# Projections and single-head attentions of a two-layer decoder: fp32 operands in place of two fp16 halves

## Chip, cores, metric

One NeuronCore of a Trainium2 chip runs the whole program. The metric is the device time of one execution in microseconds, a median over runs. TensorE multiplies (PE in the rows, its weight loads PEld), VectorE is DVE, ScalarE is ACT, GpSimd is POOL, and SyncE (SP) issues most DMAs. Inputs lie in device memory in fp32 and the result goes back there.

## What is computed

x and a context are [32, 64, 128]. Two decoder layers, each with self-attention, cross-attention and a feed-forward part, and a layer norm behind every sum:

```python
x = ln(x + L0_attn(x))            # 16 heads, causal, "shaped": beta*att + alpha*Id - gamma*MC, values are x
x = ln(x + L0_xattn(x, ctx, ctx)) # 16 heads with biases
x = ln(x + L0_ffn(x))             # ternary weights, 8-bit activations, depthwise conv, silu
x = ln(x + L1_attn(x))            # one head of 128, rotary
x = ln(x + L1_xattn(x, ctx, ctx)) # 16 heads with biases
x = ln(x + L1_ffn(x))             # one head of 128 with biases, then 8 experts, all weighted by a softmax gate
```

## The kernel before

The 2048 tokens go in 4 chunks of 512. A chunk is two streams of 256 tokens (`STREAMS`), each of two tiles of 128 (`TS`); the same step is issued for stream 0 and then for stream 1. `chunk_block` holds one chunk through everything but the eight experts. The experts of the chunk before are spread over the block of the next: `PLACES` says how many steps of them each engine takes at each named place, so every engine's order is one list in which steps of both chunks alternate. `build` runs `prologue`, a first `chunk_block` (without expert steps; it splits the experts' weights there), a loop of three, and `experts_block` for the last chunk alone. Between blocks all engines meet at a barrier and the semaphores are cleared.

A value in fp32 is kept as two fp16 halves: ScalarE copies a PSUM bank into the high half (`hi`, L977 without and L979 with a bias), VectorE subtracts it from the bank for the low half (`lo`, L1166 and L1168; `lo_of`, L1178, where the source is in SBUF). `SPLITS` numbers these pairs and `lo_done` counts them. TensorE multiplies with `mm3` (its matmuls are all issued at L671): high x high, high x low, low x high. So it is done in

- the projections: `project` with 256 columns (keys k0, k1, k2, rotary rq, rqs, rk, rks, and fq, fk), `project_queries` with four groups of 256 columns for the three attentions over many heads, `project_tiles` with 128 columns for each tile (rv, ro, o1, o2, fv, fo), and `values` with 64 columns;
- the two attentions with one head: `single_head_scores` (L782), `single_head_attend`, `single_head_out`.

Transposes (`transpose_tiles`, L703, and the probabilities at L736), the mean over a prefix (`mc`, L816) and the product with b2 (L1636) take fp32 operands already. The inner part of the attentions over many heads (`scores`, `transpose_probs`, `attend`), the convolution and the experts have fp16 operands of their own.

The order around it: TensorE projects keys and values first, then the queries; ScalarE masks the query groups (`mask_queries`, L992), VectorE stacks them (`stack_queries`, L1188 and L1191). SP sends the keys to memory and reads them back in another arrangement (`stack_keys`, L636 and L640). `normalise` (L1290) ends each layer norm, and GpSimd computes its reciprocal root (L1539). Behind the second exponential of the last attention SP issues the loads of the next chunk (`load`, L1888 and following), waits for all of them, and stores the chunk before (L1903). The loaded xT and cT land in `pr`, which the attentions use later, so they are split at the block's start (L1051, L1052, L1178). The weights of the projections are loaded into `hh` by the prologue and split from there (L428, L429, L507).

Of the kernel before, what the change touches and what calls it, by code (L numbers as in the profile page):

```python
# [83 lines left out]
SPLITS = ["x", "c", "k0", "k1", "k2", "x1", "o1", "xq", "x3", "sq0", "sk0", "sv0", "sp0",  # L84
          "so0", "x4", "o2", "x5", "sq1", "sk1", "sv1", "sp1", "so1", "x6"]
# [7 lines left out]
def split(name):  # L93

    return SPLITS.index(name) + 1

# [38 lines left out]
def allocate(nc, ctx):  # L135
# [16 lines left out]
    k.wp = sb("wp", [P, 2, len(WEIGHTS) * P], F16)  # L152
    k.wq = sb("wq", [P, 2, ATTENTIONS * G * P], F16)
# [30 lines left out]
    k.xh = sb("xh", [P, 2, CT], F16)  # L184
    k.ch = sb("ch", [P, 2, CT], F16)
    k.qh = sb("qh", [P, 2, CT], F16)
    k.kh = sb("kh", [P, 2, CT], F16)
    k.kh1 = sb("kh1", [P, 2, CT], F16)
    k.oh = sb("oh", [P, 2, CT], F16)
# [101 lines left out]
    k.lo_done = sems("lo_done")  # L291
    k.values_hi = sems("values_hi")
# [45 lines left out]
    assert k.last_sem.num - k.first_sem.num == 135  # L338
# [5 lines left out]
def shared_buffers(nc, k):  # L344
# [3 lines left out]
    k.vh, k.pth = k.kh1, k.oh  # L348
# [7 lines left out]
    k.ra, k.rb, k.rc = ([t[:, s, 1, a:a + ST] for s in STREAMS] for t, a in ((k.pr, 0), (k.pr, ST), (k.sx, 0)))  # L356
    k.xT, k.cT = k.ra, k.rb
# [7 lines left out]
def named_parts(k):  # L365
# [13 lines left out]
    def w(name):  # L379
        i = WEIGHTS.index(name)  # L380
        return k.wp[:, 0, i * P:(i + 1) * P], k.wp[:, 1, i * P:(i + 1) * P]
# [5 lines left out]
def prologue(nc, k, ins):  # L387

    with ExitStack() as ctx:

        nwp, nwq = len(WEIGHTS) * P, ATTENTIONS * G * P
        st = k.hh_f32
        st_wp, st_wq, st_wg = st[:, 0:nwp], st[:, nwp:nwp + nwq], st[:, nwp + nwq:nwp + nwq + EXPERTS]
# [7 lines left out]
        with nc.Block() as block:  # L401
# [12 lines left out]
            def _(act):  # L414
# [3 lines left out]
                act.dma_start(st_wp, ins["wp"]).then_inc(k.w_in, 16)  # L418
                act.dma_start(st_wq, ins["wq"]).then_inc(k.w_in, 16)
# [8 lines left out]
                nc.scalar.copy(k.wp[:, 0, :], st_wp).then_inc(k.w_hi, 1)  # L428
                nc.scalar.copy(k.wq[:, 0, :], st_wq).then_inc(k.w_hi, 1)  # L429
# [32 lines left out]
            def _(dve):  # L462
# [96 lines left out]
def chunk_block(nc, k, ins, chunk, out=None, before=None):  # L559
# [49 lines left out]
    def split_of(name, s):  # L609
# [4 lines left out]
            "x1": (G_, k.xh, None), "o1": (G_, k.oh, "v1"), "xq": (G_, k.xqh[:, 1], None),  # L614
# [7 lines left out]
    with nc.Block() as block:  # L622

        @block.sync
        def _(sp):
# [24 lines left out]
            for s in STREAMS:  # L650
                sp.wait_ge(k.s_exp[s], 2)
                sp.wait_ge(k.lo_done[s], split("sv1"))
# [1367 lines left out]
```

## Time and profile before

| | us |
|---|---|
| median of 3 runs | 867.32 (865.83 to 871.14) |
| span of the profiled execution | 863.8 |
| VectorE busy | 641.0 |
| TensorE busy (matmuls) | 600.1 |
| ScalarE busy | 457.2 |
| GpSimd busy | 274.2 |

The span runs from the first to the last instruction of one execution. No device time of that execution is given beside it; the median of the timed runs lies 3.5 us above its span. Busy times are of instructions that an engine executes, not of its waits. The mean granted clock of TensorE was 0.828 of 2.4 GHz; it stands at either 1.2 or 2.4 GHz.

### The profile page before, as it was taken

To read this page: it belongs to the slowest core of one execution; us is meant where nothing else is said; L and a number is where in the kernel's file an instruction comes from. 1 tells how busy PE (TensorE), PEld (TensorE's weight loads), DVE (VectorE), ACT (ScalarE), POOL (GpSimd) and SP (SyncE) were. 2 spreads that over 40 slices of the span, in tenths; PEclk is the share of its full clock that TensorE was granted. 3 is DMA by queue.
4 is the path that set the end of the run, shared out by engine and by line. 5 is a ranking of instruction groups with operands and counts; after the bars stand their busy time and mean duration, and the time that the engine had idled before them with its cause. 6 is when DMAs were issued, how large, how long until landed. Compare 5 with 4: busy or idle time off the path is not lost. (4 is left out here: it accounts for less than half of the span.)

```text
span 863.8 us, 14332 instructions
## 1 busy us (share of the span) xinstructions
PE 600.1 (69%) x5090; PEld 339.6 (39%) x5090; DVE 641.0 (74%) x1604; ACT 457.2 (53%) x927; POOL 274.2 (32%) x265
## 2 busy tenths in 40 slices
PE   0365754574788787784788787784788788785994
PEld 0333523353454334353454334353454334453331
DVE  6887866685897757785797757785797857786795
ACT  2463623352776555562776555562776555562551
POOL 6323041101232424332133424332133424331374
PEclk9976666666898898895798898895798898895898
DMA  8324000002301000002301000002301000002000
GB/s 249 113 84 134 13 1 0 2 2 61 87 28 35 2 1 1 1 2 74 88 27 36 2 1 1 1 2 74 88 26 37 2 1 1 1 2 73 1 1 12
DMA packets 42001, 29.47 MB, mean 34 GB/s; under 512 B 3577, under 2 KB 40449, under 8 KB 41538
## 3 DMA queue, kind: packets, MB, share of 16 engines
q1 hardware_dynamic: 41042, 25.97, 10.4%
q10 hardware_dynamic: 880, 2.50, 0.9%
q8 instruction: 44, 0.72, 0.4%
q14 instruction: 35, 0.29, 0.1%
HBM read 21.11 MB, written 7.34 MB: 33 GB/s over the span
## 5 line engine op out<-in xcount | busy, mean ns | idle before, releaser
L1856 POOL TENSOR_TENSOR hh<-r,hh 128x512 f16<-128x512 f32 x104 | 120.9, 1164 | 315.6 <-ACT hh L1733 303.1
L1730 ACT ACTIVATE r<-pZ,cols 128x512 f32<-128x512 f32 x102 | 70.4, 690 | 58.9 <-PE pZ L1619 54.8
L1013 ACT ACTIVATE pr<-sx 128x512 f32<-128x512 f32 x96 | 57.0, 633 | 31.0 <-DVE sx L1213 31.0
L1205 DVE TENSOR_REDUCE mx<-pS 128x8 f32<-128x512 f32 x96 | 62.4, 685 | 9.4 <-PE pS L725 9.0
L1539 POOL TENSOR_TENSOR rstd<-ve,half 128x2 f32<-128x2 f32 x40 | 28.8, 723 | 118.1 <-DVE ve L1282 117.2
L736 PE MATMUL pT<-consts,pr 128*128 128x128 f32 x384 | 58.6, 294 | 11.0 <-DVE pt L1221 9.7
L703 PE MATMUL pG<-consts,x 128*128 128x128 f32 x80 | 24.4, 410 | 57.4 <-DVE x L1290 53.2
L1221 DVE TENSOR_TENSOR pt<-pT,pt 128x512 f16<-128x512 f32 x96 | 61.9, 682 | 0.5 <-ACT pt L1006 0.4
L1213 DVE TENSOR_TENSOR sx<-pS,mx 128x512 f32<-128x512 f32 x96 | 61.4, 681 | 0.0
L1733 ACT CAST hh<-r 128x512 f16<-128x512 f32 x96 | 59.4, 618 | 3.1
L1006 ACT CAST pt<-pT 128x512 f16<-128x512 f32 x96 | 52.4, 585 | 11.9 <-PE pT L736 11.7
L736 PEld LDWEIGHTS pT<-consts,pr 128*128 128x128 f32 x384 | 44.4, 149 | 26.4 <-ACT pr L1013 17.7
L725 PE MATMUL pS<-ks,qs 128*64 128x256 f16 x384 | 41.0, 309 | 19.4 <-DVE qs L1191 15.3
L1617 PE MATMUL pY<-hh,w2e 128*128 128x512 f16 x112 | 46.8, 418 | 9.1 <-DVE ym L1800 8.6
L1863 POOL TENSOR_TENSOR acc<-acc,ym 128x512 f32<-128x512 f32 x32 | 43.2, 1350 | 30.1 <-DVE ym L1800 30.1
L1290 DVE TENSOR_SCALAR x<-z,mv,rstd 128x128 f32<-128x128 f32 x80 | 40.8, 551 | 12.3 <-POOL rstd L1539 12.1
L1617 PE MATMUL pZ<-x6h,w1e 128*128 128x512 f16 x107 | 44.7, 418 | 6.7 <-ACT r L1730 3.2
L977 ACT CAST xh<-pG 128x256 f16<-128x256 f32 x32 | 11.9, 372 | 68.0 <-PE pG L703 68.0
L1618 PE MATMUL pY<-hh,w2e 128*128 128x512 f16 x112 | 46.3, 413 | 0.0
L1619 PE MATMUL pY<-hh,w2e 128*128 128x512 f16 x112 | 46.2, 413 | 0.0
L752 PE MATMUL pG<-vb,pt 128*64 128x36 f16 x768 | 43.6, 193 | 2.6 <-DVE pt L1221 2.4
L1619 PE MATMUL pZ<-x6h,w1e 128*128 128x512 f16 x107 | 44.6, 417 | 0.0
(247 smaller groups left out, 1538.9 us busy)
## 6 DMA issues: line engine op xcount, KB each, us to landing
k_scratch<-kh SPq DMA_DIRECT2D x48, 128.0 KB, 2.0
ks<-k_scratch SPq DMA_DIRECT2D x96, 64.0 KB, 2.0
sx<-in_x SPq DMA_DIRECT2D x20, 128.0 KB, 2.9
hh<-in_w1e SPq DMA_DIRECT2D x1, 2048.0 KB, 8.2
hh<-in_w2e SPq DMA_DIRECT2D x1, 2048.0 KB, 8.7
pr<-in_xT SPq DMA_DIRECT2D x10, 128.0 KB, 2.4
pr<-in_cT SPq DMA_DIRECT2D x10, 128.0 KB, 2.5
x<-in_x SPq DMA_DIRECT2D x5, 256.0 KB, 3.1
```

The costliest lines, as they stand in the source:

```text
L736: last = nc.tensor.transpose(bank_t(s)[:, p * P:(p + 1) * P], k.pr[:, s, n % 2, p * P:(p + 1) * P], ident)
L1006: nc.scalar.copy(k.pt[:, s, n % 2, 0, :], bank_t(s)).then_inc(k.probs_hi[s], 1)
L1013: nc.scalar.activation(k.pr[:, s, n % 2, :], k.sx[:, s, n % 2, :], ACT.Exp, scale=scale_mha).then_inc(k.exps[s], 1)
L1205: V.tensor_reduce(k.mx[:, s, n % 2, :], bank_s(s).rearrange("p (h s) -> p h s", s=S), AX_X, ALU.max).then_inc(k.row_max[s], 1)
L1213: V.tensor_tensor(k.sx[:, s, n % 2, :].rearrange("p (h s) -> p h s", s=S), bank_s(s).rearrange("p (h s) -> p h s", s=S), k.mx[:, s, n % 2, ...
L1221: V.tensor_tensor(k.pt[:, s, n % 2, 1, :], bank_t(s), k.pt[:, s, n % 2, 0, :], ALU.subtract).then_inc(k.probs_lo[s], 1)
L1617: nc.tensor.matmul(o, a[0], b[0], start=start, stop=False)
L1618: nc.tensor.matmul(o, a[0], b[1], start=False, stop=False)
L1619: return nc.tensor.matmul(o, a[1], b[0], start=False, stop=stop)
L1730: nc.scalar.activation(bufs[b % len(bufs)], banks[n % len(banks)], ACT.Relu, bias=col).then_inc(k.up_read, 1)
L1733: nc.scalar.copy(k.hh[:, e % 2, j, 0, :], bufs[b % len(bufs)]).then_inc(k.h_hi, 1)
L1856: Q.tensor_tensor(k.hh[:, e % 2, j, 1, :], bufs[b % len(bufs)], k.hh[:, e % 2, j, 0, :], ALU.subtract).then_inc(k.h_lo, 1)
```

## The change

The weights of the projections stay fp32 (`wp`, `wq`, loaded straight to their place). xT and cT get buffers of their own in fp32 and are loaded there. Where a bank was split in two halves for one of these products, ScalarE copies it whole in fp32 (`copy`), VectorE does nothing, and TensorE waits for that copy (`copy_done`); its three fp16 matmuls become one with fp32 operands. k0, k1, k2, xq and x6 are still split. The rotary sums and the biased values of the last attention are written by VectorE in fp32 right where TensorE reads them. `kT` and `vT` share memory with `kh` and `kh1`, hence the waits on `stack_k1` and `stack_k2`.

```diff
-SPLITS = ["x", "c", "k0", "k1", "k2", "x1", "o1", "xq", "x3", "sq0", "sk0", "sv0", "sp0",
-          "so0", "x4", "o2", "x5", "sq1", "sk1", "sv1", "sp1", "so1", "x6"]
+SPLITS = ["k0", "k1", "k2", "xq", "x6"]
+
+COPIES = ["x1", "o1", "x3", "sv0", "sp0", "so0", "x4", "o2", "x5", "sq1", "sk1", "sp1", "so1"]
...
-    k.wp = sb("wp", [P, 2, len(WEIGHTS) * P], F16)
-    k.wq = sb("wq", [P, 2, ATTENTIONS * G * P], F16)
+    k.wp = sb("wp", [P, len(WEIGHTS) * P])
+    k.wq = sb("wq", [P, ATTENTIONS * G * P])
...
-                nc.scalar.copy(k.wp[:, 0, :], st_wp).then_inc(k.w_hi, 1)
-                nc.scalar.copy(k.wq[:, 0, :], st_wq).then_inc(k.w_hi, 1)
...
-                for n, (full, hl) in enumerate(((st_wp, k.wp), (st_wq, k.wq), (st_wg, k.wg))):
-                    dve.wait_ge(k.w_hi, n + 1)
-                    step(V.tensor_tensor(hl[:, 1, :], full, hl[:, 0, :], ALU.subtract))
+                dve.wait_ge(k.w_hi, 1)
+                step(V.tensor_tensor(k.wg[:, 1, :], st_wg, k.wg[:, 0, :], ALU.subtract))
...
             def project(w, src, bank, s):
-                mm3(bank, k.w(w), hl(src, s)).then_inc(k.bank_filled[s], 1)
+                mm(bank, k.w(w), part(src, s), True, True).then_inc(k.bank_filled[s], 1)
...
-                    last = mm3(stacked_bank(s, g), (k.wq[:, 0, cols], k.wq[:, 1, cols]), hl(k.xh, s))
+                    last = mm(stacked_bank(s, g), k.wq[:, cols], part(k.xT, s), True, True)
...
-                    last = mm3(tiles(bank)[:, i, :], hl(src, s, i), w)
+                    last = mm(tiles(bank)[:, i, :], part(src, s, i), w, True, True)
...
-                        last = mm3(bank[S * h:S * h + S, b * S:(b + 1) * S], (k.ch[:, 0, tok], k.ch[:, 1, tok]), wv)
+                        last = mm(bank[S * h:S * h + S, b * S:(b + 1) * S], k.cT[:, tok], wv, True, True)
...
-                    for a, b in ((0, 0), (0, 1), (1, 0)):
-                        last = nc.tensor.matmul(tiles(bank)[:, i, :], q[a], key[b], start=False, stop=(a == 1),
-                                                skip_group_check=True)
+                    last = nc.tensor.matmul(tiles(bank)[:, i, :], part(k.qT, s, i), part(k.kT, s, i),
+                                            start=False, stop=True, skip_group_check=True)
...
             for s in STREAMS:
-                pe.wait_ge(k.lo_done[s], split("x"))
-                project("k0", k.xh, bank_s(s)[:, 0:ST], s)
-                pe.wait_ge(k.lo_done[s], split("c"))
-                project("k1", k.ch, bank_t(s)[:, 0:ST], s)
+                project("k0", k.xT, bank_s(s)[:, 0:ST], s)
+                project("k1", k.cT, bank_t(s)[:, 0:ST], s)
...
+            def copy(name, s):
+
+                bank, dst, bias = copy_of(name, s)
+                act.wait_ge(k.bank_filled[s], filled(name))
+                if bias is None:
+                    i = nc.scalar.copy(dst, bank)
+                else:
+                    i = nc.scalar.activation(dst, bank, ACT.Identity, bias=k.col(bias))
+                i.then_inc(k.copy_done[s], 1)
...
             for s in STREAMS:
-                act.wait_ge(k.rope_done[s], 1)
-                nc.scalar.copy(k.qh[:, 0, s * ST:(s + 1) * ST], k.rc[s]).then_inc(k.hi_done[s], 1)
             experts("rope", 1)
             for s in STREAMS:
-                act.wait_ge(k.rope_done[s], 2)
-                act.wait_ge(k.stack_k2[s], 64)
-                nc.scalar.copy(k.kh[:, 0, s * ST:(s + 1) * ST], k.rc[s]).then_inc(k.hi_done[s], 1)
-                hi("sv0", s)
+                act.wait_ge(k.stack_k1[s], 64)
+            for s in STREAMS:
+                copy("sv0", s)
...
                     dve.wait_ge(k.rope_a[s], 2 * n + 2)
-                    if n:
-                        dve.wait_ge(k.lo_done[s], split("sq0"))
-                    V.tensor_tensor(k.rc[s], k.ra[s], k.rb[s], ALU.add).then_inc(k.rope_done[s], 1)
-                for s in STREAMS:
-                    dve.wait_ge(k.rope_done[s], n + 1)
-                    lo_of((k.qh, k.kh)[n], k.rc[s], ("sq0", "sk0")[n], s)
+                    V.tensor_tensor(toks((k.qT, k.kT)[n][:], s), k.ra[s], k.rb[s], ALU.add).then_inc(k.rope_done[s], 1)
...
-            lo_both("sv0")
```

`lo_both` goes from VectorE's list in the same way for x1, o1, x3, sp0, so0, x4, o2, x5, sp1 and so1, and `lo` or `lo_of` for x, c, sq1, sk1 and sv1.

## Rows read from the trace of the kernel before

**Rows 1.** The page, part 1: busy time, share of the span, instructions.
```profile
PE 600.1 (69%) x5090; PEld 339.6 (39%) x5090; DVE 641.0 (74%) x1604; ACT 457.2 (53%) x927; POOL 274.2 (32%) x265
```

**Rows 2.** Table by stretches: length, busy time (instructions) per engine, clock, DMA, GB/s.
```profile
core 0: us, PE busy (x) PEld busy (x) DVE busy (x) ACT busy (x) POOL busy (x), PEclk, DMA share, GB/s
...
430.00:449.00 19.00, 18.28 (x225) 11.17 (x224) 17.73 (x39) 15.87 (x32) 4.74 (x5) 1.00 0.12 34
...
540.00:555.00 15.00, 10.19 (x69) 6.17 (x67) 9.31 (x31) 7.37 (x17) 6.40 (x8) 0.77 0.01 1
```

**Rows 3.** Groups by line and shape, VectorE: count | busy us, mean ns | idle before.
```profile
L1166 DVE TENSOR_TENSOR xh<-pG,xh 128x256 f16<-128x256 f32 x32 | 13.4, 420 | 10.7 <-ACT xh L977 10.7
```

**Rows 4.** Timeline, TensorE: start us, us, what, count; rows of both clock levels.
```profile
88.45 1.97 PE L736 MATMUL pT<-consts,pr 128*128 128x128 f32 x8
...
415.36 1.81 PE L671 MATMUL pG<-wp,ch 128*64 128x64 f16 x96
...
417.54 1.06 PE L671 MATMUL pS<-x,consts 128*128 128x128 f32 x8
419.44 0.82 PE L671 MATMUL pS<-xh,wq 128*128 128x256 f16 x6 [0.84 <-DVE om L1348]
...
422.15 1.12 PE L1636 MATMUL pY<-gT,b 8*128 8x512 f32 x2
...
541.02 0.83 PE L671 MATMUL pG<-oh,kh 128*128 128x128 f16 x12
```

**Rows 5.** Timeline of the prologue's end, VectorE and GpSimd.
```profile
27.10 3.26 DVE L507 TENSOR_TENSOR wp<-hh,wp 128x2176 f16<-128x2176 f32 x1
30.40 1.76 DVE L507 TENSOR_TENSOR wq<-hh,wq 128x1536 f16<-128x1536 f32 x1
32.19 0.17 DVE L507 TENSOR_TENSOR wg<-hh,wg 128x8 f16<-128x8 f32 x1
...
23.90 4.18 POOL L459 TENSOR_TENSOR w1c<-x,w1c 128x512 f16<-128x512 f32 x3
```

**Rows 6.** Timeline of the first block's start, SP's issues and TensorE.
```profile
41.85 1.76 SPq L640 DMA_DIRECT2D ks<-k_scratch  x4
...
49.52 0.59 PE L671 MATMUL pS<-causalb,identb 128*128 128x512 bf16 x1 [2.70 <-issue]
```

**Rows 7.** Timeline of a loop block's start, TensorE and ScalarE.
```profile
412.69 0.82 PE L671 MATMUL pS<-xh,wp 128*128 128x256 f16 x3 [1.75 <-DVE xh L1178]
...
415.47 0.47 ACT L979 ACTIVATE kh<-pT,cols 128x256 f16<-128x256 f32 x1 [0.27 <-PE pT L671]
```

**Rows 8.** Timeline at the queries of x1 and of x4, TensorE and VectorE.
```profile
459.80 0.92 PE L671 MATMUL pS<-xh,wq 128*128 128x256 f16 x6
...
549.02 1.49 PE L671 MATMUL pS<-xh,wq 128*128 128x256 f16 x6
550.30 1.49 PE L671 MATMUL pT<-xh,wq 128*128 128x256 f16 x6
...
552.89 0.88 DVE L1191 SCALAR_TENSOR_TENSOR qs<-pS,cols,pt 128x256 f16<-128x256 f32 x2 [2.79 <-ACT pt L992]
```

**Rows 9.** Timeline at o1, TensorE.
```profile
485.46 0.90 PE L671 MATMUL pT<-wp,oh 128*128 128x128 f16 x12 [1.07 <-DVE oh L1168]
```

**Rows 10.** Timeline from the rotary sums to the first scores, VectorE and TensorE.
```profile
528.50 1.44 DVE L1483 TENSOR_TENSOR sx<-pr 128x256 f32<-128x256 f32 x2
530.15 0.76 DVE L1178 TENSOR_TENSOR qh<-sx,qh 128x256 f16<-128x256 f32 x2 [0.21 <-ACT qh L1119]
...
534.51 0.28 PE L671 MATMUL pS<-blockb,identb 128*128 128x256 bf16 x1 [3.26 <-DVE kh L1178]
```

**Rows 11.** Timeline at the second attention with one head, VectorE.
```profile
587.30 0.75 DVE L1304 TENSOR_REDUCE sm<-pS 128x2 f32<-128x256 f32 x2
```

**Rows 12.** Timeline at the end of two blocks, SP's issues.
```profile
394.97 0.39 SPq L1888 DMA_DIRECT2D pr<-in_xT  x1
...
589.52 0.37 SPq L1888 DMA_DIRECT2D pr<-in_xT  x1
...
597.67 0.42 SPq L1903 DMA_DIRECT2D out<-xr  x1
```

**Rows 13.** Groups by line and shape, weight loads: count | busy us, mean ns | idle before.
```profile
L671 PEld LDWEIGHTS pS<-xh,wq 128*128 128x128 f16 x144 | 17.8, 125 | 11.1 <-issue 5.9
...
L671 PEld LDWEIGHTS pS<-x,consts 128*128 128x128 f32 x32 | 3.9, 192 | 0.1
```

More of the change, by code:

```diff
@@ L347, in shared_buffers @@
     k.vb = [k.vb0, k.vb1, k.vb2]
-    k.vh, k.pth = k.kh1, k.oh
+    k.kT, k.vT = (t[:].rearrange("p l t -> p (l t)").bitcast(F32) for t in (k.kh, k.kh1))
+    k.pT_probs = k.oT
     k.hh_f32 = k.hh[:].rearrange("p q b l t -> p (q b l t)").bitcast(F32)
@@ L613, in split_of, with copy_of @@
             "k0": (S_, k.kh, None), "k1": (T_, k.kh1, "k1"), "k2": (T_, k.kh, "k2"),
-            "x1": (G_, k.xh, None), "o1": (G_, k.oh, "v1"), "xq": (G_, k.xqh[:, 1], None),
-            "x3": (G_, k.xh, None), "sv0": (G_, k.vh, None), "sp0": (T_, k.pth, None), "so0": (G_, k.oh, None),
-            "x4": (G_, k.xh, None), "o2": (G_, k.oh, "v2"), "x5": (G_, k.xh, None),
-            "sq1": (S_, k.qh, "fq"), "sk1": (T_, k.kh, "fk"), "sp1": (T_, k.pth, None), "so1": (G_, k.oh, None),
-            "x6": (G_, k.x6h, None),
+            "xq": (G_, k.xqh[:, 1], None), "x6": (G_, k.x6h, None),
         }[name]
         return bank, dst[:, 0, s * ST:(s + 1) * ST], dst[:, 1, s * ST:(s + 1) * ST], bias
+    def copy_of(name, s):
+        S_, T_, G_ = bank_s(s)[:, 0:ST], bank_t(s)[:, 0:ST], bank_g(s)[:, 0:ST]
+        bank, dst, bias = {
+            "x1": (G_, k.xT, None), "o1": (G_, k.oT, "v1"), "x3": (G_, k.xT, None), "sv0": (G_, k.vT, None),
+            "sp0": (T_, k.pT_probs, None), "so0": (G_, k.oT, None), "x4": (G_, k.xT, None), "o2": (G_, k.oT, "v2"),
+            "x5": (G_, k.xT, None), "sq1": (S_, k.qT, "fq"), "sk1": (T_, k.kT, "fk"), "sp1": (T_, k.pT_probs, None),
+            "so1": (G_, k.oT, None),
+        }[name]
+        return bank, toks(dst[:], s), bias
     with nc.Block() as block:
@@ L651, in _ @@
                 sp.wait_ge(k.s_exp[s], 2)
-                sp.wait_ge(k.lo_done[s], split("sv1"))
+                sp.wait_ge(k.v_biased[s], 1)
             load(sp, k, ins, (chunk + 1) % NCHUNK, k.loaded)
@@ L980, in hi, with copy_both @@
                 i.then_inc(k.hi_done[s], 1)
+            def copy(name, s):
[3 more added lines that the diff above has]
+                    i = nc.scalar.copy(dst, bank)
+                else:
+                    i = nc.scalar.activation(dst, bank, ACT.Identity, bias=k.col(bias))
+                i.then_inc(k.copy_done[s], 1)
+            def copy_both(name):
+                for s in STREAMS:
+                    copy(name, s)
             def hi_both(name):
@@ L1133, in _ @@
             multi_head(2)
-            hi_both("o2")
+            copy_both("o2")
             experts("o2")
             experts("ln4")
-            hi_both("x5")
+            copy_both("x5")
             experts("x5")
             for s in STREAMS:
-                hi("sq1", s)
-                hi("sk1", s)
-                act.wait_ge(k.v_biased[s], 1)
-                nc.scalar.copy(k.vh[:, 0, s * ST:(s + 1) * ST], k.ra[s]).then_inc(k.hi_done[s], 1)
+                copy("sq1", s)
+                copy("sk1", s)
             single_head(1)
@@ L1334, in _ @@
             experts("start")
-            for s in STREAMS:
-                lo_of(k.xh, k.xT[s], "x", s)
-                lo_of(k.ch, k.cT[s], "c", s)
             for s in STREAMS:
@@ L1508, in _ @@
             experts("ln4")
-            lo_both("x5")
             experts("x5")
             for s in STREAMS:
-                lo("sq1", s)
-                lo("sk1", s)
                 dve.wait_ge(k.bank_filled[s], filled("sv1"))
-                V.tensor_tensor(tiles(k.ra[s]), tiles(bank_g(s)[:, 0:ST]),
+                V.tensor_tensor(tiles(toks(k.vT[:], s)), tiles(bank_g(s)[:, 0:ST]),
                                 k.row("fv")[:, None, :].to_broadcast([P, TS, D]), ALU.add).then_inc(k.v_biased[s], 1)
-            for s in STREAMS:
-                dve.wait_ge(k.v_biased[s], 1)
-                lo_of(k.vh, k.ra[s], "sv1", s)
             single_head(1)
```

114 lines of the change are left out of this document (54 added, 60 removed).

## The prediction

> **What bounds the kernel now.** I read the page's busy times first. VectorE is busy 641.0 us of 863.8, TensorE 600.1 [rows 1]; neither is full, so the time lies in how they wait for one another. Next the table by stretches, cut at the stages of one block of the loop (410 to 605 us). Inside an attention over many heads (430 to 449) VectorE is busy 17.73 us of 19.00 and the granted clock of TensorE is 1.00; in the stretch between two of them (540 to 555) VectorE has 9.31 of 15.00 and the clock is 0.77 [rows 2]. The change touches nothing inside an attention over many heads, and everything between them. There the timeline is a chain: TensorE fills a bank, ScalarE copies the high half, VectorE subtracts for the low half, TensorE goes on. So each stage has to be read for which of its waits ends last.
>
> **What goes.** Per block 36 low-half subtractions of VectorE: x and c 4; x1, o1, x3 6; sq0, sk0, sv0 6; sp0, so0 4; x4, o2, x5 6; sq1, sk1, sv1 6; sp1, so1 4. One takes 0.42 us [rows 3] (a few with a bias more), so 15.1 us a block, 60.5 in four blocks. Ten high-half copies of ScalarE from SBUF go too (x, c, sq0, sk0, sv1). The other ScalarE copies stay and write fp32 from the same bank, which I cost at nothing.
>
> **What TensorE pays.** Three fp16 matmuls become one fp32 matmul, which the trace shows as two records. Rows for all shapes but one exist. The mean over a prefix is four fp32 matmuls of 128 columns: 8 records in 1.06 us at the high clock, which is 8 x 0.112 and a tail of 0.17; fp32 transposes of the same shape at the low clock take 8 x 0.213 and a tail of 0.27 in 1.97 us. 128 columns at 2.4 and 1.2 GHz are 0.053 and 0.107 us, so a record streams its columns twice. In fp16, six of 256 columns take 0.82 us (6 x 0.107 and a tail), and twelve of 128 columns 0.83 (12 x 0.056 and a tail) [rows 4]. One fp32 matmul is thus four passes where three were:
> - 256 columns: 0.43 for 0.32 at the high clock (+0.11), 0.85 for 0.64 at the low one (+0.21).
> - 128 columns: 0.22 for 0.17 (+0.05), low 0.43 for 0.32 (+0.11).
>
> A block has 42 of the first (k0, k1, k2 6; queries 24; rope 8; fq, fk 4), 40 of the second (six projections by tiles 24, scores 8, attends 8) and 32 of 64 columns (the values). The added passes are 42 x 0.11 + 40 x 0.05, or 6.6 us a block at the high clock, twice that at the low one. For 256 columns no fp32 row exists; the other neighbour is b2 with 512 columns, two records in 1.12 us where 2 x 0.427 + 0.17 would be 1.02 [rows 4]. It has only 8 rows of data, so I take the 128-row price and keep +0.10 per matmul as the upper end. The values write halves of the output partitions, and in fp16 two run at once: 96 in 1.81 us [rows 4], 0.019 each. In fp32 32 matmuls of four passes of 64 columns are 1.7 us if they still pair at the high clock and 3.4 if not; I take between, 2.3.
>
> **Prologue: -4.3.** VectorE makes the low halves of wp and wq in 3.26 + 1.76 us, and by their end nothing else runs: GpSimd's last work ends at 23.90 + 4.18 = 28.1, VectorE's at 32.19 + 0.17 = 32.4 [rows 5]. Without them GpSimd ends it. 32.4 - 28.1 = 4.3. The first block's start gains no more: its keys go through memory behind the transfer of the expert weights, come back only from 41.85 on, and the second stream's scores start at 49.52 with TensorE idle for 2.70 [rows 6]. That chain moves with the block's start.
>
> **Start of a loop block: -0.7.** TensorE stands 1.75 us for the low half of x [rows 7]; now the loaded x is used as it is. But four projections at the low clock take 3.4 for 2.56, so the last key reaches ScalarE about 0.9 earlier (415.47 becomes 414.6). ScalarE then works without a break to the queries. The slower values (+0.5) push the mean that VectorE needs next; I keep 0.7 (bounds +1.0 to -1.0).
>
> **x1 and x4, queries: +0.45 and +0.7.** Here the subtraction is hidden: the queries start at 549.02, straight behind the second stream's transposes, not at a wait [rows 8]. Every added pass of the first stream's four projections is on the path, since ScalarE's masks, and VectorE after 2.79 us of idle, wait for them [rows 8]. 4 x 0.21 = 0.85 if all at the low clock. At x4 the first stream's two groups last 1.49 each, all low; a longer run meets the rise of the clock, so 0.7. At x1 the third group lasts only 0.92 [rows 8], so the clock rises as the first stream ends, and I take 0.45.
>
> **o1 and o2: -0.45 and -0.1.** At o1 TensorE waits 1.07 us, for the low half last [rows 9]; it can start when ScalarE's copy ends, a subtraction and its hand-over earlier, -0.5, and two tiles cost +0.05 to +0.1. At o2 an expert step fills the wait.
>
> **x3, rope, scores 0: -2.1.** The projections become slower: the first stream's four and its two tiles and the second's first two cost 6 x 0.11 + 2 x 0.05, so the bank that VectorE waits for is filled 0.8 later. Then the chain gets shorter: 0.76 us of subtractions of the query and 0.21 of waiting for ScalarE, at the key again ScalarE's cast and the subtraction before TensorE may go on (0.95), and 0.75 for the values' low halves, which delays the row maximum by about 0.45. That is 0.96 + 0.95 + 0.45 - 0.8 = 1.6, and the query's two sums, 1.44 us beside GpSimd's work, may run clear of it and win up to 0.6. TensorE stands 3.26 us before these scores, from 531.3 to 534.5 [rows 10]; its own passes before them grow by 1.0, so it is ready at 532.3 and doesn't limit. I take -2.1 (bounds -1.0 and -3.0).
>
> **Single head 0: 0.** Expert steps on TensorE cover the subtractions; attend and out cost +0.15 each and win as much. **x5 and scores 1: +0.4.** The clock is low; per stream two projections (+0.43) and two tiles (+0.21), both streams 1.3 later; VectorE loses the four to six subtractions that made it late for the maximum at 587.30 [rows 11], so 0.4 stays.
>
> **Behind the last exponentials: 0.** SP issues the next block's loads at 589.52, waits for their landing, and stores at 597.67 [rows 12]; the block ends when that store lands. This chain holds no step of the change.
>
> A loop block: -0.7 + 0.45 + 0.7 - 0.45 - 0.1 - 2.1 + 0.4 = -1.8. Three of them -5.4. The first block has the same stages but the start: -1.1. The experts alone at the end: 0. Sum: -4.3 - 5.4 - 1.1 = -10.8. The profiled span of 863.8 becomes 853.0; the median of the timed runs lies 3.5 above the span (867.3), which leaves 856.5.
>
> **Rivals.**
> - *Weight loads show (slower).* An fp32 weight load lasts 0.192 us, an fp16 one 0.125 [rows 13]. If it does not hide behind the passes of the record before, each matmul of 256 columns on the path, some 22 a block (4 at the start, 4 + 4 queries, 6 at rope, 4 at x5) and 88 in all, costs up to 2 x 0.19 more: 33 us, 890. It decides from 10.8 / 88 = 0.12 us per matmul on. Against it: the mean's 8 loads hide in 8 x 0.112 us [rows 4], and 256 columns give more cover. With b2's +0.10 it gives 8.8 us, 865. The Trainium skill (TensorE: Matmul & The Clock Gate, section "Weight-path perf modes — Fast Weight Load (FWL) and DoubleRow") says that the fast weight load is left out for fp32 data. The loads' lengths agree with that; by the same page an ordinary load of 128 columns is 0.107 us, and the sum would stay as it is. Chance 0.12.
> - *Only the prologue counts.* The shorter chain at rope is given back, because an expert step or the next wait ends last there, and blocks come out even: -4.3 and little else, 863. For it: of 36 subtractions the readings above find only some ten on the path. Against it: the idle of 3.26 us before the scores. Chance 0.28.
> - *The clock follows.* TensorE does more passes and idles less; after the 3.26 us of idle the next matmuls ran at the low level. If the clock stays high there, about 1 us a block comes on top, 852 or less. Against it: the stretches at 0.77 have idle time that the change leaves. Chance 0.15.
> - The forecast: 0.45.
>
> **How the numbers follow.** About 1% is what a measurement of this kernel can tell from no change: 858.6 and below is faster. The forecast's own range is 852 to 861. From 849 (clock, and rope at its bound) to 866 (b2's price) about 8 in 10 lie; below 849 0.07, above 866 0.13. Faster: 0.15 and most of 0.45, together 0.54. Slower, above 876: 0.08 of the first rival. The same: 0.38.
>
> **What would show it.** The block ahead of the loop starts near 28.6 us, not 32.9. Fp32 projections show records 0.21 apart at the high clock and 0.43 at the low one; 0.3 and more speaks for the weight loads. Queries of the first stream at the low clock last 3.4 us from first record to fill. The idle time ahead of scores 0 shrinks from 3.26 to under 1 us. VectorE's busy time falls by some 65 us and TensorE's grows; the distance from load issue to store stays 8.1 us. A loop block, 394.97 to 589.52 from load issue to load issue [rows 12] or 194.6 us, becomes about 192.8. If a block is longer than that, the passes on the path were undercounted.

## The result, and the profile after

The changed kernel takes 844.55 us (median of 4 runs, 840.09 to 845.69) against 869.23 us (4 runs, 865.83 to 874.0) for the kernel before on the same chip: a ratio of 0.9741, 95% interval 0.9704 to 0.9779. The prediction was 856.5 with a range of 849 to 866. The direction is right; the gain is about double the forecast one, and the time lies outside the range. The profiled execution took 845.3 us with a span of 843.2, so the span fell by 20.6 us where the forecast had 10.8.

The page, part 1, answers to [rows 1]:

```profile
PE 608.5 (72%) x4634; PEld 362.6 (43%) x4634; DVE 580.2 (69%) x1458; ACT 442.0 (52%) x885; POOL 274.1 (33%) x265
```

VectorE lost 60.8 us of busy time by the page, where the forecast counted 60.5 in the blocks and 5.0 in the prologue, "some 65". The number of its instructions fell by 146, as counted (36 in each of four blocks and the prologue's two), and its groups by line add up to about 66 us less. Its records overlap in part, and that its busy time falls by less than their sum fits this. TensorE gained only 8.4. The mean granted clock of the whole profile rose from 0.828 to 0.870.

The load issues of SP and one store, timeline of the changed kernel (start us, us, what), answer to [rows 12]:

```profile
199.91 0.36 SPq L1882 DMA_DIRECT2D xT<-in_xT  x1
...
382.63 0.39 SPq L1882 DMA_DIRECT2D xT<-in_xT  x1
...
570.05 0.37 SPq L1882 DMA_DIRECT2D xT<-in_xT  x1
...
578.14 0.42 SPq L1897 DMA_DIRECT2D out<-xr  x1
...
763.25 0.37 SPq L1882 DMA_DIRECT2D xT<-in_xT  x1
```

Load issue to store stays at 8.1 us (570.05 to 578.14), as forecast. From one load issue to the next a block took 189.0, 194.6 and 194.5 us before; now it takes 182.7, 187.4 and 193.2. The three blocks of the loop run the same instructions, and they gained 6.3, 7.1 and 1.3 us. That spread is the first sign that something besides the instructions differs.

To find the place I cut each block at the end of a normalisation and at the next row maximum on VectorE. The table by stretches gives, for each, the length, the busy time of the engines, and the granted clock (third number from the end). First the kernel before, one block; the four stretches are the queries of x1, x3 to scores 0, the queries of x4, and x5 to scores 1:

```profile
core 0: us, PE busy (x) PEld busy (x) DVE busy (x) ACT busy (x) POOL busy (x), PEclk, DMA share, GB/s
454.78:464.63 9.85, 8.26 (x40) 4.51 (x40) 4.77 (x11) 5.51 (x12) 1.95 (x2) 0.73 0.22 61
524.35:535.61 11.26, 7.94 (x63) 5.27 (x64) 9.33 (x22) 5.78 (x14) 4.69 (x4) 0.98 0.00 0
548.49:556.42 7.93, 6.29 (x34) 3.91 (x34) 4.18 (x11) 4.61 (x10) 1.94 (x2) 0.77 0.00 0
580.98:587.30 6.32, 5.83 (x40) 4.76 (x40) 3.93 (x10) 2.87 (x7) 0.72 (x1) 0.58 0.00 0
```

In the kernel before all three blocks show these lengths to 0.02 us. Now the changed kernel, the same four stretches in its second and third loop block:

```profile
441.59:451.54 9.95, 8.64 (x32) 5.32 (x32) 4.02 (x10) 5.51 (x12) 1.95 (x2) 0.78 0.21 59
510.08:518.63 8.55, 8.49 (x46) 6.21 (x47) 4.78 (x15) 3.74 (x8) 3.54 (x3) 1.00 0.01 2
531.10:539.63 8.53, 7.06 (x26) 4.81 (x26) 3.42 (x9) 4.61 (x10) 1.95 (x2) 0.80 0.00 0
563.90:567.61 3.71, 3.65 (x25) 3.42 (x26) 0.85 (x3) 2.19 (x5) 0.73 (x1) 1.00 0.00 0
627.42:638.22 10.80, 9.58 (x32) 5.94 (x32) 4.02 (x10) 5.61 (x12) 1.95 (x2) 0.71 0.19 54
698.27:708.50 10.23, 10.18 (x46) 7.19 (x47) 4.78 (x14) 3.44 (x6) 2.38 (x2) 0.83 0.01 2
720.97:730.10 9.13, 7.70 (x26) 5.33 (x26) 3.42 (x8) 4.71 (x10) 1.94 (x2) 0.73 0.00 0
754.38:760.81 6.43, 6.37 (x25) 5.58 (x26) 0.85 (x4) 2.27 (x5) 0.72 (x1) 0.56 0.00 0
```

Read the first number after the stretch against the clock. At x5 the new kernel takes 3.71 us at a granted clock of 1.00 and 6.43 at 0.56; the first loop block took 3.71 too, block 0 took 6.36. TensorE is busy for all of it in either case. From x3 to scores 0 it takes 8.55 at 1.00 and 10.23 at 0.83. The kernel before had the low clock at x5 in every block and nearly the full clock (0.98) at x3. In the third loop block, at the low level as before, x5 gained nothing (6.32 to 6.43); the other two gained 2.6. Not all of the spread between blocks sits in stages that the change touches: the first feed-forward part, between the normalisation behind o1 and that of x3, where nothing was changed, took 32.45 us in each loop block before and 32.45, 31.59 and 33.11 now.

The timeline shows it matmul by matmul. First the new kernel at x5 with the high clock, then with the low one:

```profile
564.23 0.60 PE L680 MATMUL pS<-xT,wp 128*128 128x256 f32 x2
...
564.67 0.59 PE L680 MATMUL pT<-xT,wp 128*128 128x256 f32 x2
...
567.61 0.98 DVE L1318 TENSOR_REDUCE sm<-pS 128x2 f32<-128x256 f32 x2
...
754.92 1.06 PE L680 MATMUL pS<-xT,wp 128*128 128x256 f32 x2
...
755.77 1.06 PE L680 MATMUL pT<-xT,wp 128*128 128x256 f32 x2
...
760.81 0.98 DVE L1318 TENSOR_REDUCE sm<-pS 128x2 f32<-128x256 f32 x2
```

One fp32 matmul of 256 columns costs 0.44 us at 2.4 GHz (564.23 to 564.67) and 0.85 at 1.2 GHz (754.92 to 755.77). The forecast had 0.43 and 0.85; the +0.10 that it took from b2 as an upper end does not appear.

### The profile page after: what moved, and what is told of

It reads as the page before. It is cut to its first block and busy times, and to the rows that moved or that the text cites. A ratio compares the mean times of both kernels' runs of the same rounds, so it can differ in the third digit from the quotient of the medians.

```text
span 843.2 us, 13210 instructions
## 1 busy us (share of the span) xinstructions
PE 608.5 (72%) x4634; PEld 362.6 (43%) x4634; DVE 580.2 (69%) x1458; ACT 442.0 (52%) x885; POOL 274.1 (33%) x265
## 5 line engine op out<-in xcount | busy, mean ns | idle before, releaser
L717 PE MATMUL pG<-consts,x 128*128 128x128 f32 x80 | 22.4, 376 | 62.4 <-DVE x L1304 53.9
L739 PE MATMUL pS<-ks,qs 128*64 128x256 f16 x384 | 39.1, 297 | 18.2 <-DVE qs L1205 13.7
L1611 PE MATMUL pY<-hh,w2e 128*128 128x512 f16 x112 | 45.4, 406 | 8.9 <-DVE ym L1794 8.4
L1002 ACT COPY xT<-pG 128x256 f32<-128x256 f32 x32 | 11.9, 372 | 66.2 <-PE pG L717 66.2
L1611 PE MATMUL pZ<-x6h,w1e 128*128 128x512 f16 x107 | 43.4, 405 | 4.1 <-ACT r L1724 2.9
L1612 PE MATMUL pY<-hh,w2e 128*128 128x512 f16 x112 | 45.0, 402 | 0.0
L1613 PE MATMUL pY<-hh,w2e 128*128 128x512 f16 x112 | 45.0, 402 | 0.0
L1205 DVE SCALAR_TENSOR_TENSOR qs<-pS,cols,pt 128x256 f16<-128x256 f32 x32 | 14.0, 479 | 44.6 <-ACT pt L1021 44.3
```

Source lines behind the costliest of these rows:

```text
L1611: nc.tensor.matmul(o, a[0], b[0], start=start, stop=False)
L1612: nc.tensor.matmul(o, a[0], b[1], start=False, stop=False)
L1613: return nc.tensor.matmul(o, a[1], b[0], start=False, stop=stop)
```

## The experiments

Two theories at the start. **Chain:** the extra gain is that of the removed subtractions, larger than I had costed. **Clock:** the extra gain is a higher granted clock at x5, and the subtractions are worth what I costed. In all runs with extra work its results go to a scratch tile, or to a bank that is overwritten.

**1. The kernel before, clock raised at x5.**

```diff
             experts("ln4")
+            fill(8)
...
             for s in STREAMS:
+                if s:
+                    fill(2)
                 pe.wait_ge(k.ln_done[s], 5 * TS)
```

Here `fill(n)` issues n times `mm(bank_s(1), k.identb[:], k.w1c[:, 0, 0, :], True, True)`.

> The kernel before with ten extra TensorE matmuls of 128x512 in 16 bits per block (eight behind the experts' place ln4, two between the two streams' transposes of x5); their results go to a bank of scores that is free there and is overwritten. Nothing waits for them and no subtraction is removed. Clock theory (in chunks 1 and 2 the changed kernel gained 2.6 us from the end of the normalisation of x5 to the first maximum of scores1 only because the granted clock was at its high level there, where it had been at the low one): the clock rises here as well, each block of the loop gets 2 to 2.6 us shorter in this stage, 6 to 8 us in all, ratio about 0.991. Chain theory (the gain at x5 is that of the removed subtractions on VectorE): the stage stays within 0.3 us, ratio 1.000, or up to 0.5 us per block slower where the extra matmuls hold up the transposes.

Measured: 861.85 against 865.37 us, ratio 0.995 (0.9914 to 0.9987). The stretch at x5, table by stretches, second loop block:

```profile
577.71:583.29 5.58, 3.59 (x40) 2.92 (x40) 3.85 (x10) 2.76 (x7) 0.72 (x1) 0.99 0.00 0
```

and TensorE's timeline in it, the second stream's scores:

```profile
582.14 0.28 PE L671 MATMUL pS<-blockb,identb 128*128 128x256 bf16 x1 [1.40 <-DVE kh L1175]
```

The clock rose as intended in all three blocks, and the stretch shrank by 0.74 us, neither 2.6 nor zero. TensorE's busy time fell from 5.83 to 3.59, but it then stood 1.40 us for VectorE's low half of the keys. With the halves the faster clock is mostly turned into waiting. The low clock also appeared at a new place in this run: from x3 to scores 0 the first loop block took

```profile
326.95:339.89 12.94, 9.62 (x66) 5.97 (x67) 8.67 (x23) 5.43 (x12) 3.54 (x3) 0.87 0.00 0
```

against 11.26 in the other two and in the kernel before.

**2. The changed kernel with the same fillers at x5.** The same edit.

> The changed kernel with the same ten extra matmuls per block. Its chunks 0 and 3 had the low clock at x5 and did not gain there (+0.04 and +0.10 us), chunks 1 and 2 had the high one. Clock theory: chunks 0 and 3 now gain about 2.6 us each at x5, chunks 1 and 2 nothing, about 839 us against 844.5, ratio to the kernel before 0.966 to 0.969. Chain theory: nothing changes, 0.974.

Measured: 845.98 against 865.37 us, ratio 0.9769 (0.9703 to 0.9835), indistinguishable from the changed kernel (0.9741); the clock theory expected 0.966 to 0.969. x3 to scores 0 in the first loop block, and x5 in the third:

```profile
319.45:329.68 10.23, 10.18 (x46) 7.20 (x47) 4.77 (x14) 3.44 (x6) 2.39 (x2) 0.83 0.01 2
...
754.43:758.14 3.71, 3.65 (x25) 3.42 (x26) 0.85 (x3) 2.18 (x5) 0.73 (x1) 1.00 0.00 0
```

At x5 the clock theory came out exactly: 3.70 to 3.71 us now in all four blocks, block 0 included (6.36 in the changed kernel). In total it did not, since the low clock turned up elsewhere: x3 to scores 0 took 10.2 in two loop blocks where the changed kernel had it in one, and the queries of x1 and x4 took 0.5 and 0.8 us more over the three. The four stretches of all loop blocks add up to 98.5 us, against 98.4 in the profile of the changed kernel: what the clock won at x5 was paid at the other three.

**3. The changed kernel with the subtractions of the last attention put back.** TensorE waits for a subtraction behind each copy of x5, sq1, sk1, sp1 and so1 and behind the biased values; the matmuls stay fp32.

```diff
-                    pe.wait_ge(k.copy_done[s], copied("sk1"))
+                    pe.wait_ge(k.lo_done[s], subbed("sk1"))
...
+            again_both("x5")
```

> The changed kernel with the removed work of the last attention put back as extra work, fp32 matmuls kept: a subtraction on VectorE behind each copy of x5, sq1, sk1, sp1 and so1 and behind the biased values (with their cast on ScalarE), into a scratch tile, and TensorE waits for them as it waited for the halves. Chain theory: x5 to the first maximum of scores1 gets 2.5 us longer in every block, together with some 0.9 us behind the exponentials, 8 to 12 us in all, 854 to 856, ratio 0.984. Clock theory: the subtractions themselves cost about 0.45 us for x5 and 0.45 us for sk1, some 4 us in all over four blocks (848 to 849, ratio 0.978); only if the clock falls back to the low level at x5 with them is it 10 us.

Measured: 855.44 against 865.37 us, ratio 0.9852 (0.9782 to 0.9921), in the range of the chain theory. Its first and third loop block at x5:

```profile
377.57:384.77 7.20, 6.90 (x28) 5.88 (x28) 4.04 (x12) 3.02 (x7) 0.72 (x1) 0.61 0.00 0
...
764.00:770.10 6.10, 4.50 (x28) 3.78 (x28) 4.03 (x11) 2.82 (x7) 0.72 (x1) 1.00 0.00 0
```

This run happened to give both clock levels. With experiments 1 and 2 it completes a table of the x5 stretch (us):

| | low clock | high clock |
|---|---|---|
| halves, subtractions (before) | 6.32 | 5.58 |
| fp32, subtractions put back | 7.20 | 6.10 |
| fp32, no subtractions (after) | 6.43 | 3.71 |

The first row is from the profile of before and experiment 1, the last from the changed kernel. The added passes cost 0.9 and 0.5 us; taking the subtractions away gives 0.8 at the low clock and 2.4 at the high one. So neither theory holds alone. The clock alone is worth 0.7 and the change alone, at the low clock, costs 0.1. Both together are worth 2.6. The reading that fits: where TensorE is slow it is the longer path and hides VectorE (busy 5.83 of 6.32 us before); where it is fast it waits for VectorE (the 1.40 us of experiment 1), and the change takes that away (busy 3.65 of 3.71).

**4. All subtractions of activations put back,** except those of x and c, so that the fp32 matmuls, the prologue and the block's start are what is left of the change.

> The changed kernel with every removed subtraction of the activations (x1, o1, x3, the roped queries and keys, rope values, probabilities and outputs of both single heads, x4, o2, x5 and its queries, keys and values) put back as extra work with TensorE waiting for it; the matmuls stay fp32, and the prologue and the loading of x and c stay as changed. What is left of the change is then the passes of TensorE and the prologue. Chain theory: the blocks come back to those of before, less nothing: about 863 us, ratio 0.994. Clock theory (denser TensorE work keeps the clock up wherever the subtractions are): the chain gives 3.5 to 4.5 us per block, the clock keeps the rest, 858 to 861 us, ratio 0.989.

Measured: 875.14 against 865.37 us, ratio 1.0097 (1.0066 to 1.0128), outside what either theory had. The queries of x1 and the stretch from x3 to scores 0, second loop block:

```profile
455.79:465.90 10.11, 8.80 (x32) 5.41 (x32) 4.77 (x11) 5.51 (x12) 1.95 (x2) 0.77 0.21 59
...
525.19:537.82 12.63, 9.18 (x46) 6.58 (x47) 8.83 (x22) 5.73 (x14) 4.71 (x4) 0.91 0.00 1
```

The first block's scores still start 4.5 us earlier than in the kernel before, and by the last load issue the kernel is 8.3 us behind it (792.25 against 783.97). The four blocks thus lost 12.8 us, but not evenly: block 0 lost 4.9, the loop blocks 1.8, 1.8 and 4.2. The sum also holds a gain that was left in place, that of the loop blocks' starts, where x and c are not subtracted (91.1 us from load issue to first maximum in the three blocks together, 95.2 before). Apart from it the fp32 passes cost 16.9 us, an average of 4.2 a block, shifts of the clock included. The forecast's terms for passes on the path were 0.45 at x1, 0.7 at x4, 0.8 at rope and 1.3 at x5, or 3.25, and some 0.35 more at o1 and single head 0.

From this kernel to the changed one the same distance is 29.0 us, 7.3 per block for the subtractions (clock included); the forecast had about 4.7 (3.0 at rope, 0.9 at x5, 0.5 at o1, 0.3 at single head 0). So on average the passes were priced somewhat low and the worth of the removal lower still, by 2.6 us a block. At x1 the subtraction costs nothing (9.79, 10.11 and 10.87 in the three loop blocks, where the changed kernel has 10.39, 9.95 and 10.80), as the forecast had it.

**5. Only the subtractions from x3 to the end of single head 0 put back.**

> The changed kernel with the subtractions of the stretch from x3 to the end of the first single head put back as extra work (x3, the roped queries and keys with their casts on ScalarE, the rope values, the probabilities and the output), TensorE waiting for them; x5 and everything else as changed. Chain theory (the rope stretch gained 1.0 to 2.7 us per block because its subtractions went): the stretch from the end of the normalisation of x3 to the first maximum of scores0 gets 2.4 us longer in each block, and the head behind it about 1 us, 10 to 14 us in all, 855 to 858 us, ratio 0.989. Clock theory (the gain there was the clock's): the stretch stays where the clock is low (one block of three) and loses 1.7 us where it was high, 4 us in all, ratio 0.980.

Measured: 865.75 against 867.38 us, ratio 0.9981 (0.9952 to 1.001). That is some 21 us above the changed kernel, where the chain theory had 10 to 14 and the clock theory 4. The stretch in the first loop block, like the other two to 0.01 us:

```profile
327.74:341.99 14.25, 10.44 (x46) 7.20 (x47) 8.55 (x21) 5.43 (x12) 3.54 (x3) 0.87 0.01 2
```

and TensorE's timeline at scores 0:

```profile
341.13 0.28 PE L690 MATMUL pS<-blockb,identb 128*128 128x256 bf16 x1 [3.76 <-DVE dum L1243]
```

The idle time ahead of scores 0, 3.26 us in [rows 10] and none in the changed kernel, is back at 3.76. At like clocks (0.83 and 0.87) the stretch grew from 10.23 to 14.25, and the head behind it by 1.0 us: the chain theory, with more than the 2.4 that it expected. In the two loop blocks where the changed kernel had the high clock (8.55) the stretch grew by 5.7, since the clock fell as well: neither theory had both together. And x5, which is untouched, took 3.70 to 3.71 us in all three loop blocks, without any filler: where the low clock falls depends on more of the block than the stretch itself.

**6. The prologue's two subtractions put back.**

```diff
+                dve.wait_ge(k.w_in, 16 * 3)
+                hh16 = k.hh[:].rearrange("p q b l t -> p (q b l t)")
+                for src, at_ in ((k.wp, 2048), (k.wq, 5120)):
+                    n_ = src.shape[1]
+                    step(V.tensor_tensor(hh16[:, at_:at_ + n_], src[:], src[:], ALU.subtract))
```

> The changed kernel with the two subtractions over the attention weights put back in the prologue as extra work into a scratch tile (1,024 to 3,072 columns wide, on VectorE), without the casts on ScalarE. Theory that the prologue's gain is those two instructions and nothing else: the first block starts 4.3 us later, 848.5 to 849.5 us, ratio 0.979 to 0.980. Rival (they were hidden by the stream of the other weights, and the 4.9 us came from ScalarE's casts or from an earlier landing): 844 to 845, ratio 0.974.

Measured: 853.8 against 867.38 us, ratio 0.9869 (0.9785 to 0.9952), longer than both theories had. The prologue's end in VectorE's timeline:

```profile
25.93 3.26 DVE L512 TENSOR_TENSOR hh<-wp 128x2176 f16<-128x2176 f32 x1
29.22 1.76 DVE L512 TENSOR_TENSOR hh<-wq 128x1536 f16<-128x1536 f32 x1
31.02 0.17 DVE L514 TENSOR_TENSOR wg<-hh,wg 128x8 f16<-128x8 f32 x1
```

The first row maximum comes at 46.10 instead of 42.34 us, 3.8 later. At the load issues it is 3.9 us later at the end of block 0 and 8.2 at the end of block 3, although the code of the blocks is the same. Where the clock is low differs: two blocks of three have it low at x5 here (6.43, 6.40, 3.71) where one had (3.71, 3.71, 6.43), and two at x3 (10.24, 10.23, 8.55) where one had. That is 2.7 + 1.7 = 4.4 us, and the queries of x1 and x4 add 0.9, while the loop lost 4.2; the other stages of the loop took 1.1 less. So the two subtractions themselves are 3.8 us, and the rest goes with the places of the low clock in this profile.

**7. The changed kernel once more, unaltered.**

> The changed kernel again, nothing altered, for a second profile and for the same chip's times. If where in a block the clock is low is fixed by the program: the profile has x5 to scores1 at 3.7 us in chunks 1 and 2 and 6.4 in chunk 3 again. If it shifts from one execution to the next: the stretch is again one of these two values but in other chunks, and the rope stretch likewise 8.5 or 10.2. Median 843 to 850 in both cases, ratio 0.974 to 0.980.

Measured: 843.71 against 867.96 us, ratio 0.973 (0.965 to 0.981). Its x3 and x5 stretches, second and third loop block:

```profile
510.25:520.48 10.23, 10.18 (x46) 7.16 (x47) 4.77 (x13) 3.43 (x6) 2.38 (x2) 0.83 0.01 2
...
566.33:572.76 6.43, 6.38 (x25) 5.59 (x26) 0.85 (x2) 2.27 (x5) 0.72 (x1) 0.56 0.00 0
...
701.18:709.72 8.54, 8.49 (x46) 6.21 (x47) 4.77 (x13) 3.73 (x8) 3.55 (x3) 1.00 0.01 2
...
754.93:758.64 3.71, 3.65 (x25) 3.43 (x26) 0.85 (x4) 2.18 (x5) 0.72 (x1) 1.00 0.00 0
```

The same two values, but the slow block is now the second instead of the third: the place of the low clock is not fixed by the program. In both executions two of three loop blocks were fast at x5. The unaltered kernel's four runs here lie between 839.88 and 849.08 us, so two executions of one kernel can differ by several us.

**8. Clock held up at all four normalisations, changed kernel:** ten fillers ahead of the transposes of each of x1, x3, x4 and x5, and two between the streams.

> The changed kernel with ten extra matmuls of 128x512 in 16 bits ahead of each of the transposes of x1, x3, x4 and x5 and two between the two streams' transposes, while TensorE waits for the normalisation; results are overwritten. Clock theory (whatever of the stages behind them still runs at the low level gains the price of its matmuls at that level): the rope stretch takes 8.6 us in every block (10.2 in one of three in the changed kernel), x5 to scores1 3.7 us in every block, x1 and x4 to their first scores up to 1 us less each, 6 to 9 us in all, 836 to 839, ratio 0.966. If the clock doesn't follow, or the fillers hold up the transposes: 844 to 848, ratio 0.974 to 0.978.

**9. The same fillers in the kernel before.**

> The kernel before with the same extra matmuls as the changed kernel had in the run with fillers at all four normalisations, so that both can be compared with the clock held up at the same places. If the clock did the additional part of the gain (the change's own work is worth the 11 us of the forecast and the rest came with the clock): the kernel before comes down to 837 or so, 11 us above 826. If clock and removed subtractions only count together (at x5 the clock alone gave 0.74 us, the change at the low clock nothing, both together 2.6): x5 to scores1 takes 5.6 us here against 3.7, the rope stretch 11.3 against 8.7 to 10.4, x1 and x4 gain 1 to 2 us as they did in the changed kernel, and the total is 850 to 856, ratio 0.985, so that the change is worth 24 to 30 us with the clock held.

Measured: the changed kernel with them 826.0 against 867.38 us, ratio 0.9521 (0.9476 to 0.9565); the kernel before with them 853.48 against 867.96, ratio 0.9843 (0.9777 to 0.991). The clock theory had expected 0.966 for the first; the second lies in its expected range of 850 to 856. Second loop block of experiment 8:

```profile
429.75:437.67 7.92, 6.60 (x32) 4.27 (x32) 4.02 (x11) 5.46 (x12) 1.95 (x2) 1.00 0.26 73
496.82:505.48 8.66, 8.66 (x48) 6.28 (x47) 4.78 (x14) 3.80 (x7) 2.39 (x2) 1.00 0.00 0
517.95:524.79 6.84, 5.38 (x26) 3.58 (x26) 3.42 (x8) 4.61 (x10) 1.95 (x2) 1.00 0.00 0
549.07:552.77 3.70, 3.65 (x25) 3.42 (x26) 0.85 (x2) 2.19 (x5) 0.73 (x1) 1.00 0.00 0
```

and of experiment 9:

```profile
445.75:453.25 7.50, 5.84 (x40) 3.58 (x40) 4.77 (x11) 5.46 (x12) 1.95 (x2) 1.00 0.27 77
512.27:525.37 13.10, 9.84 (x77) 6.34 (x76) 9.32 (x22) 5.91 (x14) 4.69 (x4) 1.00 0.00 1
537.20:543.72 6.52, 4.61 (x34) 2.92 (x34) 4.19 (x12) 4.62 (x10) 1.95 (x2) 0.98 0.00 0
569.49:575.07 5.58, 3.59 (x40) 2.91 (x40) 3.84 (x10) 2.77 (x7) 0.72 (x1) 1.00 0.01 3
```

In these stretches both kernels are compared at one clock (over the whole profile the granted clock is 0.904 and 0.881, so not everywhere). The fp32 queries cost 0.42 us at x1 (7.92 against 7.50) and 0.32 at x4 (6.84 against 6.52). x5 to scores 1 wins 1.9. At x3 the fillers hold up the transposes (11.26 became 13.10 in the kernel before, and the changed one took 10.39 us in its other two blocks), so they are misplaced there. Held clock or not, the difference stays large: 853.48 - 826.0 = 27.5 us, with medians of 867.96 and 867.38 for the kernel before beside them; up to 1.7 of it is the fillers' own delay at x3, which all three loop blocks of experiment 9 have and two of experiment 8. The reading that the change is worth 11 us and the clock the rest falls. The changed kernel gains 18.6 us by the fillers, the kernel before 14.5.

**10. Halves again for the query projections of x1 and x4 only** (their weights split in the prologue).

> The changed kernel, but the query projections of x1 and x4 take 16-bit halves as before (their weights are split again in the prologue, x1 and x4 again on ScalarE and VectorE); all else in fp32. Theory that the fp32 matmuls of these two places cost 0.1 to 0.9 us (x1) and 0.5 to 1.2 us (x4) per block, as measured, since four passes take the place of three and the subtraction was hardly on the path: 4 us less over the loop, 1 to 2 us more in the prologue, 841 to 843 us, ratio 0.971. Rival (the subtraction of x1 and x4 costs as much as it did in the forecast, 0.45 us each, and the passes only 0.9): 844.5 to 846, ratio 0.975.

Measured: 850.49 against 867.38 us, ratio 0.9783 (0.974 to 0.9826): no gain over the changed kernel (0.9741), and above what both theories had (846 us at most). Queries of x1 and x4, second loop block:

```profile
451.05:460.66 9.61, 7.95 (x40) 4.36 (x40) 4.78 (x13) 5.50 (x12) 1.95 (x2) 0.76 0.23 62
...
541.06:548.97 7.91, 6.13 (x34) 3.82 (x34) 4.17 (x10) 4.60 (x10) 1.94 (x2) 0.79 0.00 0
```

The two stretches do win 0.3 and 0.6 us here, but the first block starts 2.4 us later, and x5, which is unchanged, ran at the low clock in all three loop blocks of the profile (6.25 to 6.26). In the three loop blocks together x1 and x4 won 3.9 us against the profile of the changed kernel, and x5 lost 4.9. The profile is of the longest of the six runs, 854.89 us.

**11. Fillers not at x3 but around the transposes of x6 at the end of a block** (8 ahead of them, 20 behind), and at x1, x4 and x5 as in 8.

> The changed kernel with the extra matmuls ahead of the transposes of x1, x4 and x5 (ten, and two between the streams), none at x3 where the experts' own matmuls already reach to the transposes, and twenty-eight more around the transposes of x6 at the end of each block, in the 3.0 and 7.4 us in which TensorE otherwise waits there. Clock theory: the projections and values at the start of a block, which run at the low level in all three blocks so far, come at the high level, 1.5 to 2.5 us per block, 5 to 7 us in all, 819 to 822, ratio 0.945. If that stretch is bound by the landing of x and c and not by TensorE: 824 to 828, ratio 0.952.

**12. The same with the halves of experiment 10.**

> The same with 16-bit halves again for the query projections of x1 and x4 (weights split in the prologue). With the clock held, eight fp32 matmuls of 256 columns take 3.4 us of TensorE per place and three passes of halves 2.6: 0.8 us less per place, with up to 0.5 back for the subtraction, 1 to 4 us less over four blocks, and 2.4 us more in the prologue: within 2 us of the version without it. If the subtraction isn't on the path: 2 us faster; if it is with all of its price: 1 to 2 us slower.

Measured: 833.52 (ratio 0.9603, 0.9538 to 0.9667) and 831.62 (0.9601, 0.953 to 0.9671) against 867.96 us. Both are slower than experiment 8. Experiment 11 is above what its theories had (828 us at most); experiment 12 lies within 2 us of it, as expected. At x4 the same fillers no longer held the clock in two of three loop blocks (8.39, 6.86 and 8.36 us in experiment 11, 6.84 in all three of experiment 8). TensorE at the end of a block of experiment 11:

```profile
566.43 1.92 PE L680 MATMUL pG<-oT,kh 128*128 128x128 f32 x8
...
583.18 0.19 PE L1626 MATMUL pZ<-wg,x6h 128*128 128x8 f16 x1 [6.17 <-issue]
```

The eight records of the last attends take 1.92 us, the low clock now sitting at the end of the block, and after twenty fillers TensorE still idles for 6.17 us; the projections behind it again ran low. From load issue to the first maximum the three blocks together took 95.0 us against 90.7 in experiment 8. The end of the block waits for something other than TensorE: VectorE and ScalarE stand still there too, for 10.1 and 11.3 us, while SP's store of the chunk before, issued at 572.94, is under way. That fits the landing of that store, but no run separates it. Halves or fp32 for the queries make no difference that this measurement can tell, as expected. Experiment 8, at 826.0 us, is the fastest version run, 18.6 us below the changed kernel.

## Why the prediction was wrong, point by point

- **x5 and scores 1: +0.4, "The clock is low".** This is the step that failed. At the low clock it nearly held (+0.1 measured). But the changed kernel had the high clock there in two of three loop blocks in both profiles, where the stretch gains 2.6 us: the passes then cost 0.5 instead of 1.3, and the removed subtractions are worth 2.4 instead of 0.9. Twice 2.6 + 0.4 is 6 us of the 9.8 by which the span was missed. I took the clock of the trace of before as a property of the place. It is not: experiments 5, 6, 7 and 10 leave the code at x5 as it is and have the low clock there in other blocks, in none or in all. What in the rest of the block decides it stays open.
- **The rival "The clock follows"** had the right time (852 or less) at a chance of 0.15, and the wrong place. At rope the clock of before was high already (0.98); the new kernel even has it low there in one block, and pays 1.7 us for it. The rival should also have been costed with the subtractions and the clock together, since a higher clock makes VectorE's chain the limit (experiments 1 and 3).
- **x3, rope, scores 0: -2.1.** Measured -2.7, -2.7 and, with the low clock, -1.0; at like clock (0.98 and 1.00) -2.7 (11.26 to 8.55). Within its bounds; the idle time ahead of the scores vanished as forecast. With fp32 matmuls kept, the subtractions there are worth 4.0 us (experiment 5).
- **x1 +0.45 and x4 +0.7.** Measured +0.5, +0.1, +0.9 and +0.5, +0.6, +1.2; at one clock +0.42 and +0.32. The forecast's terms lie within what the blocks show; at one clock the x4 term was twice too large.
- **o1 -0.45, o2 -0.1.** Measured -0.3 and -0.3 in each block.
- **Single head 0: 0.** Measured -0.4 per loop block, from the first maximum to the end of the next normalisation.
- **Start of a loop block: -0.7.** Measured -1.2, -0.5 and -2.0. It can't be told better: in experiment 1, which alters nothing there, the same stretch differs from the profile of before by -1.3, -0.1 and -0.9.
- **Prologue: -4.3.** The first row maximum came 4.9 us earlier (47.26 to 42.34), the second stream's first scores 3.2 (49.52 in [rows 6] to 46.36); the two subtractions alone are 3.8 (experiment 6), where the term was 4.3. Block 0 up to its load issue came to -6.1 where -5.4 was forecast.
- **Behind the last exponentials: 0.** Load issue to store stayed at 8.1 us; from the first maximum of the second head to the load issue a block takes 0.2 us more (587.30 to 589.52, now 567.61 to 570.05).
- **Weight loads show.** They did not: fp32 matmuls stand 0.44 and 0.85 us apart, the price of their four passes, though the loads for the stacked queries last 250 ns on average in the groups by line. The passes on the path, 3.25 us a block and 0.35 at o1 and single head 0, came out at 4.2 on average (experiment 4), which holds shifts of the clock too.
- **Only the prologue counts** falls with experiments 4 and 5.

Without the 6 us of x5 in two blocks the span would have fallen by 14.6 us, where 10.8 were forecast. Of the other 3.8, 1.6 lie at the starts of the loop blocks (which I can't separate from their scatter), 1.2 at single head 0 and 0.7 in block 0.

The Trainium skill (TensorE: Matmul & The Clock Gate, section "HAM oscillation — how this bites in real kernels") says that idle gaps of TensorE bring it back to the low clock and advises to shape the loop so that it stays at the high one. Experiment 8 agrees: with the gaps at the normalisations filled, the stretches behind them ran at 1.00 in all three loop blocks, and the kernel took 826.0 us. The same page (section "What's actually happening") says that how many matmuls run slow varies from run to run of one kernel. Experiment 7 agrees: 6.43 and 3.71 us changed places between blocks.

## What to carry to other kernels

Price a stretch at both clock levels and for both chains, TensorE's and that of the copies. At the low clock the removed subtractions of a stretch can be worth 0.8 us, at the high one 2.4, and the trace of before shows only one of the two cells. Where a profile has identical blocks that differ by more than a few tenths, compare their granted clocks before anything else. And where TensorE waits on a normalisation ahead of short, dense work, matmuls that nobody reads can be worth more than the change under study, if they are not put where other work already reaches to the end of the wait.

## What was not expected of the hardware

- The same code of a block ran a stretch in 3.71 or 6.43 us in one execution, and which block got which changed from one execution to the next.
- A delay of 3.8 us ahead of the loop came with another 4.2 us within it, where the low clock then fell in more places (experiment 6; this is one profile, and the interval of that run's ratio is 1.7% wide; but the run's median is 9 us above that of the changed kernel as well).
- Where the clock was raised at one stretch the low level turned up at another (experiments 1, 2 and 11), so that gains of 2.7 us at x5 in two blocks left the total unchanged (experiment 2).
- Twelve matmuls whose results nobody reads, at each of four normalisations, made the kernel before faster by 1.6% and the changed one by a further 2.2% (826.0 against 844.55).
